# Loading x in a second layout, and summing the second batch by halves of tokens, in a gated cross-attention and expert kernel

## The diff under test

x is passed in a second time, transposed, and loaded straight into `x_col`; the transposes on TensorE and the copies on ScalarE for it are gone. The loads have another order and the first weight piece is cut in two. Small tiles of the routing lie in unused columns of a PSUM bank, and some of its operations have another form or engine. The sums of batch 1 lie in two banks by halves of tokens, and start nine steps behind instead of eight; the last four down steps are done for the first half of tokens, then for the second. Several pieces of work change their place in an engine's queue. The core of the diff:

```diff
-PIECES = (2, 2, 4, 4, 4)
+PIECES = (1, 1, 2, 4, 4, 4)
-DOWN_LAG = 8
+DOWN_LAG = (8, 9)
+SPLIT = 4
@@ hid_done
-    return late.get(s, min(s - 2, STEPS) if s < STEPS else STEPS)
+    return late.get(s, s - 2 if s < 27 else s - 1)
@@ build: tiles
+        best = [ps_gate[b][:, 64:96]... for b in range(B)]  
-        ps_fin = [Y[0], H1[0], H2[0]]
+        ps_fin = [Y[0], H1[1], H2[1]]
@@ sync
+            sp.dma_start(par_q[:], params_q).then_inc(s_par_q, 16)
             sp.dma_start(x_in[:, 0], x_rows[0]).then_inc(s_x[0], 16)
-            sp.dma_start(par_q[:], params_q).then_inc(s_par_q, 16)
+            sp.dma_start(w_raw[:, 0:1], weights[:, 0:1]).then_inc(s_w[0], 16)
             sp.dma_start(x_in[:, 1], x_rows[1]).then_inc(s_x[1], 16)
             for q, n in enumerate(PIECES):
-                if q == 1:
+                if q == 2:
                     sp.wait_ge(s_par_b, 16)
@@ gpsimd
-            for h in range(2, 11):
+            for h in range(2, 12):
                 w_low(h)
             power(4, 3, slice(0, T))
-            w_low(11)
@@ scalar
             act.dma_start(par_a[:], params_a).then_inc(s_par_a, 16)
+            act.dma_start(x_col[:, 0], x_columns[:, 0]).then_inc(s_xc[0], 16)
             act.dma_start(par_b[:], params_b).then_inc(s_par_b, 16)
+            act.dma_start(x_col[:, 1], x_columns[:, 1]).then_inc(s_xc[1], 16)
@@ gap(b)
-                act.activation(half_tanh[:, b], diff[:, b], ACT.Tanh, scale=0.5).then_inc(s_gap, 1)
+                act.activation(half_tanh[:, b], diff[:, b], ACT.Tanh, scale=-0.5).then_inc(s_gap, 1)
+                act.wait_ge(s_gp, 4)
+                act.wait_ge(s_gap, b + 1)
+                for r in range(2):
+                    act.activation(p12[:, b, :, r], half_tanh[:, b], ACT.Identity, bias=half_gate[:, 0:1],
+                                   scale=half_gate[:, 1 - r:2 - r]).then_inc(s_p12, 1)
@@ scalar, in order
             act.activation(k_col[:], ps_k[:, 0:B * J], ...)
-            x_columns(0)
...
-            x_columns(1)
...
             w_high(0)
+            w_high(1)
             exps(0, 0, 1)
             exps(0, 1, 2)
             exps(0, 2, 3)
+            exps(0, 3, 4)
             exp_columns(0, 0, HALF_COLS[0])
-            exps(0, 3, 4)
-            w_high(1)
             exp_columns(0, 1, HALF_COLS[1])
...
                 if s == 0:
+                    exp_columns(1, 2, slice(0, TOK))
                     gap(0)
...
-                if s == 1:
-                    exp_columns(1, 2, slice(0, TOK))
...
             for half, cols in enumerate(HALF_COLS):
-                if half == 0:
-                    act.wait_ge(s_y, STEPS + 1)
-                act.activation(y_col[:, 1, cols], Y[1][:, cols], ACT.Copy).then_inc(s_yc, 1)
+                act.wait_ge(s_y, STEPS - SPLIT + 1 + half)
+                act.activation(y_col[:, 1, cols], Y[1 - half][:, cols], ACT.Copy).then_inc(s_yc, 1)
@@ vector: best_two, probabilities
-                dve.tensor_tensor(diff[:, b], best[:, b, :, 1], best[:, b, :, 0], ALU.subtract).then_inc(s_diff, 1)
+                dve.tensor_reduce(diff[:, b], best[b][:, :, 0:2], AX.X, ALU.subtract).then_inc(s_diff, 1)
...
-                for r in range(2):
-                    note(dve.scalar_tensor_tensor(out=p12[:, b, :, r], in0=half_tanh[:, b], ...))
+                dve.wait_ge(s_p12, 2 * b + 2)
...
-                    note(dve.tensor_tensor(prob_pair[:, :, 0:E], pr[:, b, :, 0], pr[:, b, :, 1], ALU.add))
+                        note(dve.tensor_reduce(prob_pair[:, :, 0:E], both, AX.X, ALU.add))
@@ vector, in order: par_q and wq_centred now ahead of the statistics of x_in[:, 0]
-                if s == 26:
+                if s == 24:
                     dve.wait_ge(s_yt, 1)
                     dve.tensor_tensor(y_out[:, 0], x2[:, 0], tiles(ps_fin[0]), ALU.add).then_inc(s_fin, 1)
@@ tensor
-                pe.matmul(Y[b][:, cols], w_hi[:, h, w3], hid_hi[:, s % RING, cols], ...)
+                for bank_, cols in ([(Y[0], slice(0, TOK))] if b == 0 else [(Y[1 - k], HALF_COLS[k]) for k in halves]):
+                    pe.matmul(bank_[:, cols], w_hi[:, h, w3], hid_hi[:, s % RING, cols], ...)
...
-            keep_warm(6, Y[0])
+            keep_warm(4, Y[0])
-            pe.wait_ge(s_const, 3)
-            x_transposes(0)
             pe.wait_ge(s_par_a, 16)
             pe.matmul(ps_k[:, 0:B * J], par_a[:, C_WK:C_WK + D], ctx_col, start=True, stop=True).then_inc(s_kps, 1)
-            x_transposes(1)
...
-                if s >= DOWN_LAG:
-                    down(s - DOWN_LAG)
+                if s >= DOWN_LAG[0] and s - DOWN_LAG[0] < HALVES:
+                    down(s - DOWN_LAG[0]).then_inc(s_y, 1)
+                if s - DOWN_LAG[1] >= HALVES:
+                    if s - DOWN_LAG[1] == HALVES:
+                        pe.wait_ge(s_fin, 1)
+                    down(s - DOWN_LAG[1]).then_inc(s_y, 1)
...
-                if s == 25:
+                if s == 24:
                     y_transposes(0, 0, slice(0, T))
-            for s in range(STEPS - DOWN_LAG, STEPS - 1):
-                down(s)
-            for cols in HALF_COLS:
-                down(STEPS - 1, cols)
-            for half, rows in enumerate(HALF_TILES):
-                y_transposes(1 + half, 1, rows)
+            for s in range(STEPS - DOWN_LAG[1], STEPS - SPLIT):
+                down(s).then_inc(s_y, 1)
+            for s in range(STEPS - SPLIT, STEPS):
+                last = down(s, (0,))
+            last.then_inc(s_y, 1)
+            for s in range(STEPS - SPLIT, STEPS - SPLIT + 2):
+                down(s, (1,))
+            y_transposes(1, 1, HALF_TILES[0])
+            for s in range(STEPS - SPLIT + 2, STEPS):
+                last = down(s, (1,))
+            last.then_inc(s_y, 1)
+            y_transposes(2, 1, HALF_TILES[1])
```

More of the change, by code:

```diff
@@ L36 @@
 SHORT = 4
-DOWN_LAG = 8
-LAST = (STEPS - 1) % RING
+DOWN_LAG = (8, 9)
+SPLIT = 4
 LOW_BY_VECTOR = STEPS - 2
@@ L62, in bank_of, with build @@
     return s if s < 3 else (s - 3) % 2
-def build(nc, x, params_a, params_q, params_b, weights, out, scratch):
+def build(nc, x, x_columns, params_a, params_q, params_b, weights, out, scratch):
     x_rows = x.rearrange("b (p i) d -> b p i d", i=T)
@@ L120, in build @@
         sc = sb("sc", [P, B, T, E])
-        best = sb("best", [P, B, T, E])
-        which = sb("which", [P, B, T, E], U32)
-        hot = sb("hot", [P, B, T, 2, E])
         diff = sb("diff", [P, B, T])
@@ L126, in build @@
         p12 = sb("p12", [P, B, T, 2])
-        pr = sb("pr", [P, B, T, 2, E])
-        prob = sb("prob", [P, B, T, E])
+        prob_1 = sb("prob_1", [P, T, E])
         prob_pair = sb("prob_pair", [P, T, P], F32R)
@@ L153, in build @@
         ps_k, ps_a, ps_c, ps_v = H1[0], H1[1], H2[0], H2[1]
-        ps_x = [PB[0], Y[1]]
         ps_sim = [[PB[1], Y[0]], [Y[1], Y[1]]]
@@ L159, in build @@
         ps_gate, ps_prob = [Y[0], Y[1]], [Y[0], Y[1]]
-        ps_fin = [Y[0], H1[0], H2[0]]
+        best = [ps_gate[b][:, 64:96].rearrange("p (i e) -> p i e", e=E) for b in range(B)]
+        which = [ps_gate[b][:, 96:128].bitcast(U32).rearrange("p (i e) -> p i e", e=E) for b in range(B)]
+        hot = [ps_gate[b][:, 128:192].rearrange("p (i r e) -> p i r e", r=2, e=E) for b in range(B)]
+        prob_0 = ps_gate[0][:, 256:288].rearrange("p (i e) -> p i e", e=E)
+        pr = [ps_gate[b][:, 192:256].rearrange("p (i r e) -> p i r e", r=2, e=E) for b in range(B)]
+        ps_fin = [Y[0], H1[1], H2[1]]
         def tile_of(banks, b, i, n=D):
@@ L177, in build @@
         s_var, s_rstd = sem("variance_ready"), sem("rstd_ready")
-        s_xt, s_xc = sem("x_transposed_psum"), sem("x_columns_ready")
+        s_xc = [sem("x_columns_landed0"), sem("x_columns_landed1")]
         s_sim, s_top, s_exp = sem("sim_psum"), sem("top_ready"), sem("exp_ready")
@@ L183, in build @@
         s_sc, s_diff, s_gap = sem("gate_scores_psum"), sem("score_gap_ready"), sem("gap_tanh_ready")
+        s_p12 = sem("two_probs_ready")
         s_pp, s_pt, s_pc = sem("prob_pair_ready"), sem("probs_transposed_psum"), sem("prob_columns_ready")
@@ L197, in _ @@
         def _(sp):
+            sp.dma_start(par_q[:], params_q).then_inc(s_par_q, 16)
             sp.dma_start(x_in[:, 0], x_rows[0]).then_inc(s_x[0], 16)
-            sp.dma_start(par_q[:], params_q).then_inc(s_par_q, 16)
+            sp.dma_start(w_raw[:, 0:1], weights[:, 0:1]).then_inc(s_w[0], 16)
             sp.dma_start(x_in[:, 1], x_rows[1]).then_inc(s_x[1], 16)
             for q, n in enumerate(PIECES):
-                if q == 1:
+                if q == 2:
                     sp.wait_ge(s_par_b, 16)
                 h = sum(PIECES[:q])
-                sp.dma_start(w_raw[:, h:h + n], weights[:, h:h + n]).then_inc(s_w[q], 16)
+                if q:
+                    sp.dma_start(w_raw[:, h:h + n], weights[:, h:h + n]).then_inc(s_w[q], 16)
             sp.wait_ge(s_pc, 2)
@@ L290, in w_high @@
```

(57 more changed lines are left out.)

## The computation

```python
# x (2, 512, 128); ctx (2, 77, 128); 8 experts, the best 2 for each token; all float32
def attention(q_in, k_v):
    q = q_in @ Wq + bq; k = k_v @ Wk + bk; v = k_v @ Wv + bv
    return softmax(q @ k.T * 128 ** -0.5) @ v
def ffn(x):
    scores = einsum('btd,ed->bte', x, gate_w)
    top_scores, top_idx = top_k(scores, 2)
    probs = sum(one_hot(top_idx, 8) * softmax(top_scores)[..., None], axis=-2)
    h1, h2 = split(einsum('btd,ehd->bteh', x, w12))          # 256 hidden each
    expert_out = einsum('bteh,edh->bted', silu(h1) * h2, w3)
    return sum(probs[..., None] * expert_out, axis=-2)
x = x + tanh(g_xattn) * attention(layernorm(x), ctx)
x = x + tanh(g_ffn) * ffn(layernorm(x))
```

## Where the time went without the edit

| | |
|---|---|
| median of 3 runs | 99.14 us (99.13 to 99.15) |
| profiled execution's own time | 99.61 us |
| span of its trace | 97.8 us |
| TensorE busy | 89.1 us (91%) |
| VectorE / ScalarE / GpSimd busy | 65.9 / 60.6 / 64.0 us |
| data moved | 6.75 MB |

### One profiled run, no edit

The page is one execution under the profiler, slowest core; times in us unless marked ns, Lnnn a source line. Parts: engine busy times, 40 slices in busy tenths (PEclk is TensorE's granted clock), DMA queues, the critical chain, the costliest instruction groups (busy, mean ns, idle before and its releaser), DMA issues.

```text
span 97.8 us, 1450 instructions
## 1 busy us (share of the span) xinstructions
PE 89.1 (91%) x421; PEld 71.0 (73%) x421; DVE 65.9 (67%) x184; ACT 60.6 (62%) x131; POOL 64.0 (65%) x68
## 2 busy tenths in 40 slices
PE   4999797995999899999999999999999999999760
PEld 3788465975887568888888788888888888885540
DVE  3485889299999955584798565967754966578020
ACT  3238891977684999381656375577994865787020
POOL 6656443968542999997555555579697557469800
PEclk9999999999999999999999999999999999999999
DMA  2989950000000000000000004990000020000003
GB/s 43 341 243 373 420 219 8 0 7 0 0 0 0 3 0 0 0 0 0 0 7 0 0 10 142 348 369 2 0 0 7 0 107 0 0 0 3 0 0 107
DMA packets 2472, 6.75 MB, mean 69 GB/s; under 512 B 280, under 2 KB 920, under 8 KB 2464
## 3 DMA queue, kind: packets, MB, share of 16 engines
q1 hardware_dynamic: 2176, 6.37, 18.1%
q10 hardware_dynamic: 288, 0.28, 0.9%
HBM read 6.11 MB, written 0.54 MB: 68 GB/s over the span
## 4 chain that ended last, share of the span: by engine, by line
PE 72%; DVE 13%; POOL 6%; issue 4%; ACT 2%; DVEq 0%
PE H1a L683 10%; PE H2a L683 9%; PE H1b L683 8%; PE H2b L683 8%; PE Ya L713 4%; PE Yb L713 4%; PE Ya L717 4%; PE Ya L715 4%; DVE glu L517 4%; PE Yb L717 4%; PE Yb L715 4%; POOL hid_lo L249 3%; PE Ya L640 3%; POOL rstd L238 2%; DVE x L448 2%
## 5 line engine op out<-in xcount | busy, mean ns | idle before, releaser
L249 POOL TENSOR_TENSOR hid_lo<-hid,hid_hi 128x512 fp32r<-128x512 f32 x31 | 40.2, 1310 | 15.7 <-ACT hid_hi L364 15.6
L364 ACT ACTIVATE hid_hi<-hid 128x512 fp32r<-128x512 f32 x32 | 19.6, 623 | 1.1 <-DVE hid L527 1.1
L243 POOL TENSOR_TENSOR w_lo<-w_raw,w_hi 128x384 fp32r<-128x384 f32 x16 | 16.0, 1012 | 5.3 <-ACT w_hi L290 4.5
L517 DVE TENSOR_TENSOR glu<-silu,H2a 128x512 f32<-128x512 f32 x16 | 11.0, 686 | 10.8 <-ACT silu L358 10.6
L358 ACT ACTIVATE silu<-H1a 128x512 f32<-128x512 f32 x16 | 9.5, 595 | 10.9 <-PE H1a L683 10.8
L517 DVE TENSOR_TENSOR glu<-silu,H2b 128x512 f32<-128x512 f32 x15 | 10.3, 685 | 6.5 <-ACT silu L358 6.5
L358 ACT ACTIVATE silu<-H1b 128x512 f32<-128x512 f32 x15 | 8.9, 597 | 9.1 <-PE H1b L683 9.1
L527 DVE TENSOR_TENSOR hid<-glu,PBa 128x512 f32<-128x512 f32 x16 | 10.8, 682 | 0.0
L527 DVE TENSOR_TENSOR hid<-glu,PBb 128x512 f32<-128x512 f32 x16 | 10.6, 680 | 0.0
L238 POOL TENSOR_TENSOR rstd<-var_eps,minus_half 128x4 f32<-128x4 f32 (+1 forms) x5 | 4.5, 895 | 6.1 <-DVE var_eps L429 6.1
L290 ACT ACTIVATE w_hi<-w_raw 128x384 fp32r<-128x384 f32 x16 | 7.9, 514 | 0.0
(11 more groups left out here) (183 smaller groups left out, 203.9 us busy)
## 6 DMA issues: line engine op xcount, KB each, us to landing
w_raw<-weights SPq DMA_DIRECT2D x3, 768.0 KB, 8.3
spread<-scratch SPq DMA_DIRECT2D x4, 512.0 KB, 5.2
w_raw<-weights SPq DMA_DIRECT2D x2, 384.0 KB, 4.8
x_in<-x SPq DMA_DIRECT2D x2, 256.0 KB, 3.5
out<-x_n SPq DMA_DIRECT2D x1, 256.0 KB, 2.0
out<-x_n SPq DMA_DIRECT2D x2, 128.0 KB, 1.8
par_a<-params_a ACTq DMA_DIRECT2D x1, 142.0 KB, 3.3
par_b<-params_b ACTq DMA_DIRECT2D x1, 133.0 KB, 3.4
```

The source lines that it names most:

```text
L243: pool.tensor_tensor(out=w_lo[:, h], in0=w_raw[:, h], in1=w_hi[:, h], op=ALU.subtract).then_inc(s_wlo, 1)
L249: pool.tensor_tensor(out=hid_lo[:, s % RING], in0=hid[:, s % SHORT], in1=hid_hi[:, s % RING], op=ALU.subtract).then_inc(s_hlo, 1)
L364: act.activation(hid_hi[:, s % RING], hid[:, s % SHORT], ACT.Copy).then_inc(s_hhi, 1)
L517: dve.tensor_tensor(glu[:, s % RING], silu[:, s % SHORT], H2[bank_of(s)][:], ALU.mult).then_inc(s_glu, 1)
```

## Expected

TensorE was taken to bound the long middle, with head and tail as chains through several engines; 0.7 + 1.6 + 1.5 - 0.2 - 1.6 = 2.0 us off 99.14 gives 97.1, put at 97.3 us, range 96.1 to 98.6.

## On the chip

Change in run time: +1.0%.

The kernel takes 100.44 us (median of 4 runs) against 99.15 us before: ratio 1.0102, interval 1.0061 to 1.0142, so it is slower by 1.0%. Of its six executions on record four took 100.01 to 100.49 us and two, 101.86 and 101.94, were slow ones; ratios and intervals in this document leave slow executions out, medians don't. The profiled execution is the one of 101.94 us (span 100.2 us), so its trace has a longer head than that of the median run.

A forecast was written before the change was run, and what follows sets the result against it.

The forecast's parts named there:

- The head: Start of the kernel: first score tile could start about 1.4 us earlier; 0.7 us gain counted, given the added loads.
- The first steps: First steps after the head: an earlier copy of transposed exponentials and a shorter VectorE queue, 1.6 us gained in sum.
- The first term: First steps: copy of transposed exponentials moves ahead of the score gap wait, so TensorE's 1.1 us wait goes.
- The second term: First steps: routing in PSUM shortens VectorE's queue, perhaps worth another 0.5 us.
- The wait in step 24: Step 24: batch 0's result transposes move there, ahead of ScalarE's unchanged copy of sums; TensorE idles about 1.6 us.
- The tail: End: GpSimd's residue earlier, two-bank copying and interleaved halves gain 1.5 us; splitting batch 1 sums costs 0.2 us.
- The way to be slower: Late loads cost head 1 us, shorter queue brings nothing, tail gives 0.5, stall stays: 100.3 us; chance of slower 0.06.

## Looking back

### Why the prediction was wrong

The forecast was 97.3 us; the kernel took 100.44. The main cause of the slowdown is the head. With the head of before put back alone, and all else of the change kept, the kernel took 98.06 us, 1.0% below the kernel before; with the new head it is 1.0% above. So the new head costs 2.0% of the time, 2.0 us, and the rest of the change is a gain of 1.0 us.

**The head (forecast: 0.7 us gained; measured: 2.0 us lost). This step failed.** It reasoned that VectorE's first score tile waited for TensorE's queue, that the new order could start it 1.4 us earlier, and that half of that would be left once the added loads had had their share. TensorE did its part: it began these scores at 6.04 instead of 7.77 us. But the share of the loads was larger than the whole. With 512 KB more, and a weight piece set ahead of the rows of batch 1, the rows of x took 4.9 us from issue to landing instead of 3.5 (3.7 with the x column loads alone left out). VectorE works in order and takes the statistics of batch 1 before the first score tile. So that tile came not earlier but 0.7 us later in the profile of the changed kernel (9.28 against 8.55 us), and with the new head 1.1 to 1.3 us later than with the old one (9.53 us with the clock level kept up and 9.66 us with ScalarE's copy moved, against 8.38 us with the old head put back). Removing the x column loads alone let it start at 7.76 us and took 0.9% off the time.

The second part of the head was not in the forecast at all: TensorE's clock. Before, TensorE had six idle products and eight transposes in its first microseconds, and was at the upper level, 2.4 GHz, when it came to the scores. Now it has four idle products and then a wait of 0.5 us for the key copy, and in the traces it stays at 1.2 GHz far longer: the six idle products ahead of the steps took 2.91 us instead of 1.64, and in the profiled execution the level rose only at about 21 us. What the level costs was seen with ten idle products at the start. There it rose early, fell again right behind a wait of 1.4 us, and the kernel took 101.52 us (with ScalarE's copy moved too); with that wait filled by six more idle products the granted clock stayed at 1.00 in nine of ten executions and the median was 99.43 us, 2.1 us less.

When the level rises changes from run to run: at about 21 and 17 us in two profiles whose heads are the same (the changed kernel, and the one with ScalarE's copy moved), and at about 10 us in one without the x column loads. The Trainium skill, "TensorE: Matmul & The Clock Gate", section "What's actually happening", says that the lower level is the default, that activity releases it, and that the number of slow products varies from run to run of one kernel; the traces agree.

How the two parts share the 2.0 us of a median run is not settled by an experiment. Step 2 starts 1.5 us later than with the old head when the level is kept up throughout (21.69 against 20.18 us), 1.9 us later where it rose at 17 us, 3.5 us later in the profiled execution. Late data and the order of work thus are the larger part where the level rises in time, and the clock adds from 0.4 to 2 us. And the kernel with the level kept up was no faster than the one with the same copy moved and nothing else (ratios 1.0010 and 0.9993), which speaks for the clock as the smaller part of a median run. An estimate says the same. Behind the start of step 2 the traces of kernels with the same steps agree within 0.1 us (74.35 us to the last addition in the changed kernel, 74.41 with the old head). The changed kernel's four faster executions have spans of 98.2 to 98.7 us, against 100.2 in the profiled one with step 2 at 23.68 us; so their step 2 starts at about 21.7 to 22.2 us, at most 0.5 us later than with the level kept up. No trace of such an execution is there to confirm it.

**The first steps (forecast: 1.6 us gained; measured: 1.6 us).** The first term, 1.1 us, was right: the wait for the transposed exponentials is gone, and from the first product of step 2 to the first of step 10 (37.45 us before, 39.61 now) 1.2 us are won. The second term, 0.5 us for a shorter queue of VectorE, is met in number only. VectorE is busy for 2.1 us less up to step 24 (36.3 against 38.4 us), but TensorE's one wait for it there is longer, not shorter (0.59 against 0.35 us). The other 0.4 us come from step 10 to step 24, at up to 0.04 us a step (2.04 instead of 2.08 us), and why is not shown.

That VectorE's work got shorter is seen in the routing. Before, its sum into `prob_pair` took 0.92 us and ended together with GpSimd's residue of the weights:

```profile
24.00 1.01 POOL L243 TENSOR_TENSOR w_lo<-w_raw,w_hi 128x384 fp32r<-128x384 f32 x1 [0.31 <-ACT w_hi L290]
24.14 0.92 DVE L504 TENSOR_TENSOR prob_pair<-pr 128x32 fp32r<-128x32 f32 x1
```

As a reduction that reads PSUM it takes 0.22 us, again while GpSimd computes such residues (25.91 to 30.84 us). The Trainium skill, "SBUF — State Buffer", section "SBUF: two separate sides", says that an operation of VectorE with two inputs in SBUF and one of GpSimd that reads SBUF exclude each other for a whole instruction; these rows agree.

**The wait in step 24 (forecast: 1.6 us lost; measured: 1.5 us).** Right in its size. That TensorE's idle time counts in full was not quite so: with ScalarE's copy moved ahead of the silu of that step, and nothing else, the wait of 1.5 us went, a new one of 0.4 us came behind it, and the time fell by 1.1%, in the trace by 0.9 us.

**The tail (forecast: 1.5 us gained less 0.2 us; measured: 0.6 to 0.8 us in all).** Right in kind, too large. GpSimd's last residues did end 1.2 us sooner after the last up product (5.5 us behind it instead of 6.7), and TensorE's wait of 0.7 us for them is gone. But TensorE itself is then the bound: with a lag of nine it has one more down product behind the last up product, and from the one to the last down product it took 7.6 us, before 7.7. The gains of about 0.3 us each are a last up product that comes sooner and a shorter way from the last product to the last addition (1.54 against 1.86 us).

**The way to be slower.** It gave 100.3 us, with late loads and a head that loses 1 us. The time was near by chance, the parts were not: the head lost 2 us, and the first steps gave 1.6 us instead of the 1.1 counted there.

### What to carry to other kernels

A load that replaces work on an engine is priced by what lands after it: look which engine, working in order, waits next for a transfer that now lands later. Work taken off TensorE ahead of a dense stage can take the clock of that stage with it; compare how long the same product takes there, and test by filling the waits. Where a change is made of parts, put back the head, the middle or the tail alone: here one part hid the gain of the others.

### What the runs showed of the hardware

The granted clock reads 1.00 in the head of the changed kernel although its six idle products of 512 columns took 2.91 us, against 1.64 at the upper level; in the traces of this case it shows 0.50 only after the level has risen once and fallen, as in the runs with ten idle products, where the same six products took 2.91 us too. Weight loads tell the levels apart too: 0.33 against 0.19 us.

With ten idle products at the start the level rose at about 5.5 us and fell again at about 12 us. Before the fall TensorE did small products of 77 to 154 columns and waited for 0.7 us in one trace and 1.4 us in the other; the granted clock came back to 1.00 at about 22 us, among the first steps. Raising the level early and losing it again was no better than four idle products: ratio 1.0174 (1.0110 to 1.0239) against 1.0102 (1.0061 to 1.0142).
